# Relative attention: the older pair's products between the two score tiles, its exponentials between the two copies

### What does this kernel compute?

```python
dots = jnp.einsum('bhid,bhjd->bhij', q, k) * SCALE
dist = jnp.clip(seq[None, :] - seq[:, None], -MAX_POS, MAX_POS) + MAX_POS
bias = conv[:, dist]
attn = jax.nn.softmax(dots + bias[None], axis=-1)
out = jnp.einsum('bhij,bhjd->bhid', attn, v)
out = out.transpose(0, 2, 1, 3).reshape(b, n, h * dv)
return out @ W_out + b_out
```

### What was edited?

On ScalarE the copy of the second score tile of step i moves from before the exponentials of step i - 10 to behind them. On TensorE the scores of the second tile move to the end of the step, behind the products of step i - 11, and the turning of the maxima moves to its start. VectorE's order is as before.

```diff
             for i in range(NI + 24):
                 if i < NI:
                     copy_scores(i, 0)
-                    copy_scores(i, 1)
                 for u in units_at(i, 9):
                     copy_shift(u)
                 if 0 <= i - LAG < NI:
                     exponential(i - LAG)
+                if i < NI:
+                    copy_scores(i, 1)
                 for u in units_at(i, 19):
                     invert_totals(u)
...
             for i in range(NI + 24):
+                for u in units_at(i, 8):
+                    turn_maxima(u)
                 if i < NI:
                     scores(i, 0)
-                    scores(i, 1)
-                for u in units_at(i, 8):
-                    turn_maxima(u)
                 for u in units_at(i, 9):
                     spread_shift(u)
                 for u in units_at(i, 21):
                     project(u)
                 if 0 <= i - LAG - 1 < NI:
                     product(i - LAG - 1)
+                if i < NI:
+                    scores(i, 1)
```

### What does the profiler show before the change?

One profiled execution on the slowest core, in us unless ns is written; L12 is line 12 of the kernel. 1 busy time (PEld: TensorE's weight loads), 2 busy tenths in 40 slices (PEclk: granted clock), 3 DMA queues, 4 the chain that ended last, 5 costly groups with the idle time before them and its releaser, 6 DMA issues. The chain is left out here.

```text
span 5479.2 us, 61341 instructions
## 1 busy us (share of the span) xinstructions
PE 3835.4 (70%) x17365; PEld 1660.1 (30%) x17365; DVE 3453.2 (63%) x6666; ACT 3011.1 (55%) x3182; POOL 1797.2 (33%) x1567
## 2 busy tenths in 40 slices
PE   4425646455564277788678786588889999999997
PEld 2203434333443022222122222342233333333332
DVE  4417787667877466676366774310388878878876
ACT  1003565535655145667455577123477777777775
POOL 0024565535645355667456678001100000000000
PEclk9657877678776566778677888799899999999998
DMA  4642121212212333330323320241100000000000
GB/s 167 207 157 72 69 85 61 102 64 74 85 61 76 104 80 94 85 81 11 78 78 76 94 62 21 83 172 41 37 6 18 18 7 18 18 5 18 18 7 31
DMA packets 232726, 361.31 MB, mean 66 GB/s; under 512 B 51904, under 2 KB 173300, under 8 KB 222164
## 3 DMA queue, kind: packets, MB, share of 16 engines
q1 hardware_dynamic: 209252, 245.21, 15.2%
q0 software_dynamic: 21520, 111.93, 5.8%
q10 hardware_dynamic: 1632, 0.39, 0.0%
HBM read 227.43 MB, written 129.65 MB: 65 GB/s over the span
## 5 line engine op out<-in xcount | busy, mean ns | idle before, releaser
L1132 POOL TENSOR_TENSOR a_probs<-a_probs,a_FFT 128x1536 f32<-128x1536 f32 (+1 forms) x320 | 945.2, 2967 | 609.4 <-ACT a_probs L1210 609.2
L1339 DVE CUSTOM_DVE_ANT_0 a_trash<-a_max_ps,a_FF 128x512 f32<-128x512 f32 (+3 forms) x1280 | 734.0, 607 | 271.5 <-PE a_max_ps L1249 248.8
L1249 PE MATMUL a_max_ps<-a_kg,a_qg 96*128 96x512 bf16 (+3 forms) x1280 | 485.9, 422 | 271.7 <-DVE a_part_max L1339 154.1
L1875 PE MATMUL a_t_ps<-a_qg,a_kg 64*128 64x512 f32 x2048 | 576.6, 665 | 114.2 <-ACT a_ring L1827 96.3
L1827 ACT ACTIVATE a_ring<-a_t_ps 128x1024 f32<-128x1024 f32 x512 | 509.0, 1023 | 260.8 <-PE a_t_ps L1882 212.4
L1210 ACT ACTIVATE a_probs<-a_t_ps 128x1536 f32<-128x1536 f32 (+1 forms) x320 | 401.2, 1254 | 363.9 <-PE a_t_ps L1270 363.3
L1964 DVE TENSOR_TENSOR a_ring<-a_ring,a_shift 128x2048 f32<-128x2048 f32 x256 | 584.0, 2283 | 2.2 <-ACT a_shift L1832 2.2
L1231 ACT ACTIVATE a_probs<-a_probs 128x2048 f32<-128x2048 f32 (+1 forms) x320 | 525.3, 1650 | 74.8 <-POOL a_probs L1132 47.4
L1836 ACT ACTIVATE a_ring<-a_ring 128x2048 f32<-128x2048 f32 x256 | 488.6, 1909 | 102.8 <-DVE a_ring L1964 102.8
L1950 DVE TENSOR_TENSOR a_m<-a_m,a_ring 128x2048 f32<-128x2048 f32 x192 | 439.1, 2287 | 134.0 <-ACT a_ring L1827 86.5
L1908 PE MATMUL a_pv_ps<-a_ring,a_vg 128*32 128x512 f32 x2048 | 492.8, 601 | 6.8 <-ACT a_ring L1836 6.1
(11 more groups left out here) (286 smaller groups left out, 5798.3 us busy)
## 6 DMA issues: line engine op xcount, KB each, us to landing
a_FFT<-FFK SPq DMA_DIRECT2D x56, 256.0 KB, 2.7
a_qg<-QS SPq DMA_DIRECT2D x32, 384.0 KB, 8.6
a_kg<-KS SPq DMA_DIRECT2D x8, 1536.0 KB, 9.5
a_kg<-KS SPq DMA_DIRECT2D x8, 1152.0 KB, 7.7
XT<-l_ln_xt SPq DMA_DIRECT2D x16, 512.0 KB, 2.6
p_xt<-XT POOLq DMA_DIRECT2D x16, 512.0 KB, 5.6
V<-p_v SPq DMA_DIRECT2D x8, 1024.0 KB, 6.2
a_vg<-V SPq DMA_DIRECT2D x16, 512.0 KB, 8.0
```

Source lines behind the costliest of these rows:

```text
L1132: pool.tensor_tensor(out, out, FFT[:, J:J + 1, c0:CHUNK].broadcast_to([P, GH - HELD, CHUNK - c0]), ALU.subtract).then_inc(t_added[1], 1)
L1249: pe.matmul(max_ps[:, k % 2, 0:w], qg[0:ROWS, u, h, t * P:(t + 1) * P], kg[0:ROWS, u, h, ch * CHUNK:ch * CHUNK + w], start=True, stop=True ...
L1339: dve.tensor_tensor_reduce(trash[:, k % 2, 0:w], max_ps[:, k % 2, 0:w], FF[:, t, ch * CHUNK:ch * CHUNK + w], 1.0, -BIG, ALU.subtract, ALU.max,
L1875: last = pe.matmul(out(h), kg[own(h), g % 2, J * P:(J + 1) * P], qg[own(h), u % 2, :], start=True, stop=step is None and not near)
```

### What were the times without the change?

| what | value |
|---|---|
| measured time, median of three | 5467.14 us |
| the profiled execution's own time | 5480.73 us |
| its span | 5479.2 us |
| mean granted clock of TensorE | 0.81 |
| TensorE matmuls, busy over the span | 3835.4 us (70%) |
| VectorE busy over the span | 3453.2 us (63%) |
| ScalarE busy over the span | 3011.1 us (55%) |
| shift subtraction (L1964), 256 times | 584.0 us |
| running maximum (L1950), 192 times | 439.1 us |
| exponentials (L1836), 256 times | 488.6 us |
| score copies (L1827), 512 times | 509.0 us |

### Did it help?

Change in run time: +11.1%.

The changed kernel takes 6074.9 us (median of four runs, 6069.97 to 6089.43) against 5472.68 us for the kernel before, measured with it: a ratio of 1.1105, 95% interval 1.1081 to 1.1130, or 602 us more. The number of instructions is the same, 61341. ScalarE and VectorE are busy as long as before; TensorE is busy 172 us longer (4007.1 against 3835.4 us), at a mean granted clock of 0.79 against 0.81.

The account below looks back on a forecast made before the run. TensorE bounds the kernel before; the change closes a one-step loop. A unit takes 65.4 us against 47.8; 17.6 x 30.75 units adds 541 us, giving 6010, plus 10 for the clock: 6020 us, range 5910 to 6140.

Parts of the forecast that it names:

- What bounds the kernel before: Relative attention before the change: TensorE nearest its limit, busy 90.41 of 100 us; a step takes 5.97 us.
- The length of the loop: Plain steps: maximum 2.29, subtraction 2.28, exponential 1.91 and copy 1.02 make 7.50 us, about 7.45 with overlap.
- The inversion and the output addition: Per unit: inverting the totals on ScalarE adds 1.6 us, adding outputs on VectorE adds 1.1 us.
- The start of a unit: First two of eight steps, with turning of the maxima and spreading of the shift in the chain: estimated at 18 us.
- leaned up by 10 us for the clock: TensorE idles more, so its granted clock, 0.91, may fall: 10 us added to the forecast.
- The rival: VectorE runs ahead, the loop never binds, TensorE's copy waits vanish: stage ends at 5362 us; faster by over 1% 0.02.
- A ring of twelve steps: Buffer ring of 12 steps: claimed to give no slack, as the loop is one of program order, not of buffers.

### Why was the prediction right?

The prediction was 6020 us with a range of 5910 to 6140, and 0.96 for slower; the changed kernel took 6074.9 us, 602 us more than before.

**The main cause.** The change closes a loop of one step between two engines that take their work in program order. VectorE takes the maximum of a step when ScalarE's second copy is done, and then subtracts the shift; the exponential waits for that subtraction, and the next second copy now stands behind the exponential. With one edit, the subtraction moved one step earlier on VectorE and everything else of the change kept, the kernel took 5668.5 us: 406 of the 602 us came back, and they are this loop. The timelines agree: counted by the spacing of VectorE's subtractions, the last six of the eight steps of a unit shrank by 12.9 us, 396 us in all, and the first two did not. The Trainium skill ("PSUM — Partial Sum Buffer", section "Engine vs sequencer instructions") states that the queues of ScalarE and VectorE are strictly first in, first out; the traces agree: from 4200 to 5900 us an exponential waited up to 4.8 us for its subtraction, with the copy of a score tile behind it.

**What bounds the kernel before: right.** TensorE was busy 90% of the time from 4600 to 4700 us and a step took 5.97 us in the mean. With the changed order the busiest engine, TensorE, is busy 73% of the time from 4800 to 5000 us.

**The length of the loop: right.** The prediction added maximum, subtraction, exponential and copy to about 7.45 us a step. The plain steps of the changed kernel are 7.43 to 7.45 us. An instruction of 0.69 us put into the loop ahead of each maximum lengthened such a step to 8.04 us, though VectorE is idle 40% of the time, and the kernel took 6155.9 us.

**The inversion and the output addition: right.** They were put at 1.6 and 1.1 us over the loop; the step with the inversion took 8.87 us, 1.43 over 7.44, and the one with the addition 8.57 us in most units, 1.13 over it. In every fourth unit that step took 10.7 us, as the next maximum came later, which makes its mean 9.11 us; this wait was not foreseen.

**The start of a unit: the size came out, by an estimate without a working, and the folding was left out.** The prediction put the first two steps of a unit at 18 us without working it out; they measured 18.27 (3.34 + 14.93), so how close that came is luck in part. It matters, as these steps took 9.54 us before: 8.7 of the 19.6 us by which a unit grew, 268 of the 602 us, lie there. The folding of the two halves of the maxima at the end of a unit has no term in the prediction; the step that holds it took 8.70 us, 1.26 over 7.44. That is 39 us in 30.75 units, most of the 55 us by which the prediction was low.

Two things lengthen the start. The first maximum of a unit now needs a copy that stands on ScalarE behind the copy of the shift and an exponential: it started 0.8 us ahead of the copy of the shift before and now starts 4.5 us after that copy has started, 5.3 us later in the mean. And the way from the folding to the copy of the shift takes 12.8 us in place of 9.3. The turning now comes ahead of any scores of the new unit, so TensorE stands idle for the last maximum first, and what follows runs at the lower clock. The turning in the changed kernel, and what follows it, from TensorE's timeline:

```profile
4922.61 1.97 PE L1890 MATMUL a_turn_ps<-ident,a_m 128*128 128x128 f32 x8 [6.37 <-DVE a_m L1955]
4924.51 2.08 PE L1876 MATMUL a_t_ps<-a_qg,a_kg 64*128 64x512 f32 x4
```

And the granted clock there, in the window row (clock third from the end):

```profile
4922.00:4928.00 6.00, 5.39 (x18) 3.14 (x18) 6.00 (x4) 0.00 (x0) 0.00 (x0) 0.51 0.00 0
```

After 6.37 us idle the clock is 0.51, the lower of the two levels, 1.2 of 2.4 GHz; eight turning matmuls take 1.97 us. In the kernel before they took 1.09 us after 1.13 us idle:

```profile
4598.81 1.09 PE L1889 MATMUL a_turn_ps<-ident,a_m 128*128 128x128 f32 x8 [1.13 <-DVE a_m L1953]
```

The first scores took 2.08 us where four such take 1.13 where the clock is full. The Trainium skill ("TensorE: Matmul & The Clock Gate", section "What's actually happening") states the two levels, 1.2 GHz for an idle array and 2.4 GHz for a busy one; these rows agree with that. The prediction leaned up by 10 us for the clock. The eight turning matmuls and the four score matmuls alone are 0.88 + 0.95 = 1.83 us over their time at full clock; over 30.75 units that is an estimate of 56 us, which is part of the longer start and not on top of it.

With the turning moved behind the first scores the kernel took 6031.7 us, 43 less, and with the subtraction moved too it took 5618.3 us. So 406 us of the loss are the loop through VectorE and some 50 us the place of the turning. The remaining 149 us lie in the first two steps of a unit, which still take 16.5 us against 9.5, while the other six are 1.8 us a unit shorter than before. Most of it goes with the first maximum, which stays 4.5 us behind the copy of the shift; no run moved that maximum alone, so this last part is read from the timelines and not shown by a run.

**The rival: did not happen.** The strongest way to a kernel that is not slower was that VectorE ran ahead of the loop, and that TensorE's waits for the copies, 81.7 us in 1200, went away. VectorE can't run ahead of a copy that waits for its own subtraction, and TensorE still waited 72.2 us in 1700 for the copies.

**What the prediction did not see.** It spoke of one loop only. TensorE's new order has a loop of its own as long as ScalarE keeps the old one: products wait for the exponential, the second scores stand behind the products, and the exponential stands behind the copy of those scores. With TensorE's order changed alone the kernel took 5974.7 us, with ScalarE's alone 5969.5 us, 507 and 502 us more than before. In the whole change TensorE's loop is open, as the exponential no longer stands behind the second copy, so the omission did not move the forecast; the two losses overlap, 602 us in all and not 1009. They overlap at the start of a unit too: its first two steps took 15.4 us with ScalarE's order alone, 17.9 with TensorE's alone and 18.3 with both, against 9.5 before, as each order by itself puts the first maximum behind the shift.

### What carries over to other kernels?

Before an instruction is moved on an in-order engine, follow what it waits for round all engines until the chain comes back to it, and count the steps that the round takes: its length divided by that count is a floor under the step, however idle the engines are and however deep the buffers. A ring of twelve steps did not help, since the loop ran through program order; moving one subtraction one step ahead did. Two reorderings that each close such a loop are best timed one at a time as well as together, as their losses overlap. And look at the steps where a unit begins or ends apart from the plain ones: here two of eight steps held 8.7 of the 19.6 us.

### What was not expected of the hardware?

TensorE's clock fell in a loop with idle time of only 2.06 us a step: with TensorE's order changed alone, sixteen product matmuls took 1.92 us in one step and 3.58 us in the next, at a granted clock of 0.99 before and 0.60 during them. So in this loop the wait was paid twice, as idle time and as slower products. In the changed kernel TensorE stood idle for 1.95 and 2.27 us ahead of the products of two plain steps, and from 4200 to 5900 us the product matmuls took 686 ns in the mean, against 598 from 4200 to 5400 us of the kernel before. There the plain steps stayed at 7.44 us, as the products are no part of the loop that sets them.
